# A layer norm's turn split over two chunks, finer parts in the last chunk, and one joint tail

### What is the reference?

```python
rhat = edge_vec / (jnp.linalg.norm(edge_vec, axis=-1, keepdims=True) + 1e-12)
Y1 = SQ3 * rhat
emb = _radial_embedding(edge_length)               # 8 gaussians
h = jax.nn.silu(emb @ mlp_w0 + mlp_b0)
h = jax.nn.silu(h @ mlp_w1 + mlp_b1)
w = (h @ mlp_w2 + mlp_b2).reshape(-1, 4, MUL)      # MUL = 32
ss, vv = xs[senders], xv[senders]                  # projected node features, gathered
m0 = w[:, 0] * ss
m1 = w[:, 1][:, :, None] * ss[:, :, None] * Y1[:, None, :]
m2 = w[:, 2][:, :, None] * vv
m3 = w[:, 3] * (jnp.einsum('emc,ec->em', vv, Y1) / SQ3)
msg = segment_sum(..., receivers)                  # of all four
x = _layernorm(x + msg @ W_out / ..., axis=-1)     # (x - m) / sqrt(v + 1e-5)
```

### What does the change do?

A turn of the layer norm is spread over two chunks: VectorE takes the statistics at the end of a chunk (`begin_rows`), ScalarE the square root at the beginning of the next, ahead of the edges' square root, and VectorE finishes it between the next chunk's halves (`finish_turn`). Turns begin at chunk 16 and none begins in the last chunk, so 95 tiles are done in turns and 3 in the tail. The last chunk's first half is worked in two parts, so that the odd tiles that it doesn't have are left out, and its second half in three parts instead of two. The tail's three tiles are loaded by one DMA and share one square root and one reciprocal. SyncE reads the two flags before the last window is stored instead of after it.

```diff
-LAG = 18
-EARLY = CHUNKS - LAG
+LAG = 16
+EARLY = CHUNKS - LAG - 1
-END_PARTS = ((0, 8, 2), (8, HALF_V, 2))
+LAST_PARTS = (((0, 8, 1), (8, HALF_V, 2)), ((0, 8, 2), (8, 12, 2), (12, HALF_V, 2)))
...
 # SyncE, chunk
-                if norms:
-                    sp.wait_ge(turn_ln[4], c - LAG + 1)
-                    sp.dma_start(out[bass.ds((c - LAG) * P, P), :], ln_out[b][:, :]).then_inc(ln_saved[b], 16)
+                if norms and from_chunk(at, LAG + 1) and has_next(at):
+                    save_turn(c - LAG - 1, 1 - b)
 # SyncE, end
-            save_window(CHUNKS - 1, *windows(CHUNKS - 1, 1))
+            window, = windows(CHUNKS - 1, 1)
+            save_turn(EARLY - 1, (EARLY - 1) % 2)
...
+            sp.wait_ge(flag_ready, 1)
+            flags = [sp.value_load(flag[0:1, i:i + 1], min_val=0, max_val=P) for i in range(2)]
+            save_window(CHUNKS - 1, window)
...
-            for i in range(TAIL):
-                row = (EARLY + i) * P
-                sp.dma_start(ln_in[i][:, :], node_sum[row:row + P, :]).then_inc(tail_loaded, 16)
+            sp.dma_start(tail_in[:, :, :],
+                         node_sum[EARLY * P:NODE_TILES * P, :].rearrange("(t p) f -> p t f", p=P))\
+              .then_inc(tail_loaded, 16)
...
 # ScalarE, chunk
+                if norms and from_chunk(at, LAG + 1):
+                    deviation(turn_ln, c - LAG - 1)
                 if has_next(at):
                     edge_norms(c + 1)
...
-                if norms:
-                    deviation(turn_ln, c - LAG)
                 if has_next(at, 2):
                     cast_rows(*after(k, b, 2), None if at is None else at + 2)
...
 # VectorE, chunk
                 messages(k, b, at, 0)
-                if norms:
-                    turn = 2 * k + b - LAG
-                    dve.wait_ge(ln_loaded[b], 16 * (k - LAG // 2 + 1))
-                    if from_chunk(at, LAG + 2):
-                        dve.wait_ge(ln_saved[b], 16 * (k - LAG // 2))
-                    normalize(ln_in[b], ln_out[b], turn_ln, turn)
                 if at == CHUNKS - 1:
                     add_window(at - 1)
+                elif norms and from_chunk(at, LAG + 1):
+                    finish_turn(k, b)
                 messages(k, b, at, 1)
-                if from_chunk(at, 1) and at != CHUNKS - 1:
-                    add_window(2 * k + b - 1)
+                if at == CHUNKS - 1:
+                    finish_turn(k, b)
+                else:
+                    if norms:
+                        dve.wait_ge(ln_loaded[b], 16 * (k - LAG // 2 + 1))
+                        begin_rows(ln_in[b], turn_ln, 2 * k + b - LAG)
+                    if from_chunk(at, 1):
+                        add_window(2 * k + b - 1)
...
 # VectorE, tail
-            dve.wait_ge(tail_loaded, 16 * TAIL)
+            stats, variance, deviation, inverse, result = tail_ln
+            dve.wait_ge(tail_loaded, 16)
             for i in range(TAIL):
-                normalize(ln_in[i], ln_out[i], tail_ln, i)
+                nc.vector.bn_stats(tail_stat[:, i, :], tail_in[:, i, :]).then_inc(stats, 1)
+            dve.wait_ge(stats, TAIL)
+            for i in range(TAIL):
+                nc.vector.bn_aggr(tail_mv[:, i, :], tail_stat[:, i, :]).then_inc(stats, 1)
...
+            nc.vector.reciprocal(tail_rs[:, :], tail_sd[:, :]).then_inc(inverse, 1)
+            dve.wait_ge(inverse, 1)
+            for i in range(TAIL):
+                nc.vector.tensor_scalar(tail_out[:, i, :], tail_in[:, i, :], tail_mv[:, i, 0:1], tail_rs[:, i:i + 1],
+                                        ALU.subtract, ALU.mult).then_inc(result, 1)
```

More of the change, by code:

```diff
@@ L39 @@
 SHARING = CHUNKS // 2 - 2
-LAG = 18
-EARLY = CHUNKS - LAG
+LAG = 16
+EARLY = CHUNKS - LAG - 1
 TAIL = NODE_TILES - EARLY
-END_PARTS = ((0, 8, 2), (8, HALF_V, 2))
-assert 2 * LAST_B <= HALF_V and CHUNKS % 2 == 0 and NODE_GROUPS % RING == 0 and LAG % 2 == 0
+LAST_PARTS = (((0, 8, 1), (8, HALF_V, 2)), ((0, 8, 2), (8, 12, 2), (12, HALF_V, 2)))
+assert 2 * LAST_B <= 8 and CHUNKS % 2 == 0 and NODE_GROUPS % RING == 0 and LAG % 2 == 0
 def spread(ap, axis, n):
@@ L193, in build @@
         flag = sb("flag", [1, 2], I32)
-        ln_in = [sb(f"ln_in{b}", [P, P]) for b in range(TAIL)]
-        ln_out = [sb(f"ln_out{b}", [P, P]) for b in range(TAIL)]
+        ln_in = [sb(f"ln_in{b}", [P, P]) for b in range(2)]
+        ln_out = [sb(f"ln_out{b}", [P, P]) for b in range(2)]
+        tail_in = sb("tail_in", [P, TAIL, P])
+        tail_out = sb("tail_out", [P, TAIL, P])
+        tail_stat = sb("tail_stat", [P, TAIL, 6])
+        tail_mv = sb("tail_mv", [P, TAIL, 2])
+        tail_var = sb("tail_var", [P, TAIL])
+        tail_sd = sb("tail_sd", [P, TAIL])
+        tail_rs = sb("tail_rs", [P, TAIL])
         ln_stat = sb("ln_stat", [P, 6])
@@ L259, in build @@
         unit_ready = sem("unit_ready")
-        end_gathered = sem("end_gathered")
+        end_gathered = [sem(f"end_gathered{i}") for i in range(len(LAST_PARTS[1]) - 1)]
         rows_free = sem("rows_free")
@@ L311, in each_chunk @@
                 body(k, 1, None, False)
-            with eng.Fori(LAG // 2, CHUNKS // 2 - 2) as k:
+            for c in range(LAG, LAG + 2):
+                body(c // 2, c % 2, c, True)
+            with eng.Fori(LAG // 2 + 1, CHUNKS // 2 - 2) as k:
                 body(k, 0, None, True)
@@ L487, in save_window, with save_turn @@
                 sp.dma_start(window, new_sum[:, :]).then_inc(window_saved, 16)
+            def save_turn(turn, half):
+                sp.wait_ge(turn_ln[4], turn + 1)
+                sp.dma_start(out[bass.ds(turn * P, P), :], ln_out[half][:, :]).then_inc(ln_saved[half], 16)
             def chunk(k, b, at, norms):
                 c = 2 * k + b
-                if norms:
+                if norms and has_next(at):
                     sp.dma_start(ln_in[b][:, :], node_sum[bass.ds((c - LAG) * P, P), :]).then_inc(ln_loaded[b], 16)
@@ L523, in chunk @@
                 sp.dma_start(old_sum[:, :], window).then_inc(window_read, 16)
+            for half in range(2):
+                sp.sem_inc(ln_saved[half], 16)
             each_chunk(sp, chunk)
-            save_window(CHUNKS - 1, *windows(CHUNKS - 1, 1))
-            sp.wait_ge(window_saved, 16 * CHUNKS)
[L530 to L534, removed]
+            window, = windows(CHUNKS - 1, 1)
+            save_turn(EARLY - 1, (EARLY - 1) % 2)
+            for half in range(2):
+                sp.wait_ge(left_saved[half], 16 * CHUNKS // 2)
+                sp.wait_ge(ln_saved[half], 16 + 16 * ((EARLY + 1 - half) // 2))
+            sp.wait_ge(flag_ready, 1)
+            flags = [sp.value_load(flag[0:1, i:i + 1], min_val=0, max_val=P) for i in range(2)]
+            save_window(CHUNKS - 1, window)
+            sp.wait_ge(window_saved, 16 * CHUNKS)
+            with sp.If(flags[0] > 0):
                 with sp.Fori(0, EDGE_TILES) as i:
@@ L546, in _ @@
                     sp.sem_inc(tile_done, 1)
-            with sp.If(sp.value_load(flag[0:1, 1:2], min_val=0, max_val=P) > 0):
+            with sp.If(flags[1] > 0):
                 with sp.Fori(0, EARLY) as i:
@@ L562, in _ @@
                 sp.wait_ge(tail_ln[4], i + 1)
-                sp.dma_start(out[row:row + n, :], ln_out[i][0:n, :]).then_inc(tail_saved, 16)
+                sp.dma_start(out[row:row + n, :], tail_out[0:n, i, :]).then_inc(tail_saved, 16)
             sp.wait_ge(tail_saved, 16 * TAIL)
@@ L624, in chunk @@
                             continue
-                        at_end = at == CHUNKS - 1 and h == 1 and v - HALF_V >= END_PARTS[1][0]
+                        part = sum(v - h * HALF_V >= v0 for v0, _, _ in LAST_PARTS[1][1:])
+                        at_end = at == CHUNKS - 1 and h == 1 and part > 0
                         pool.indirect_dma_start(rows[b][h][:, v - h * HALF_V, :], None, table[:, :],
                                                 bass.IndirectOffsetOnAxis(ap=idx[b][:, v:v + 1], axis=0))\
-                            .then_inc(end_gathered if at_end else gathered[b][h], 16)
+                            .then_inc(end_gathered[part - 1] if at_end else gathered[b][h], 16)
             each_chunk(pool, chunk)
@@ L769, in sum_messages @@
                         continue
-                    if ends_in_parts and v - HALF_V == END_PARTS[1][0]:
-                        pe.wait_ge(msg_ready, 2 * c + h + 2)
+                    for part, (v0, _, _) in enumerate(LAST_PARTS[1]):
+                        if ends_in_parts and part > 0 and v - HALF_V == v0:
+                            pe.wait_ge(msg_ready, 2 * c + h + part + 1)
                     s = v % 2
@@ L1026, in _ @@
                     deviation(again_ln, i)
-            for i in range(TAIL):
-                deviation(tail_ln, i)
+            act.wait_ge(tail_ln[1], 1)
+            nc.scalar.activation(tail_sd[:, :], tail_var[:, :], ACT.Sqrt).then_inc(tail_ln[2], 1)
         @block.vector
@@ L1189, in messages @@
                 n = 2 * c + h
```

(51 more changed lines are left out.)

### What does the profiler show before the change?

One profiled execution on the slowest core, in us unless ns is written; L12 is line 12 of the kernel. 1 busy time (PEld: TensorE's weight loads), 2 busy tenths in 40 slices (PEclk: granted clock), 3 DMA queues, 4 the chain that ended last, 5 costly groups with the idle time before them and its releaser, 6 DMA issues. The chain is left out here.

```text
span 3942.5 us, 71709 instructions
## 1 busy us (share of the span) xinstructions
PE 3078.0 (78%) x15508; PEld 2005.4 (51%) x15508; DVE 2659.9 (67%) x6621; ACT 1545.5 (39%) x2549; POOL 2902.8 (74%) x3087
## 2 busy tenths in 40 slices
PE   6777777777878787778788777878787787878777
PEld 5554444544555555455555555545454554555454
DVE  5665665666666767676666777667666766766677
ACT  3332333344344434444443444444334444433443
POOL 3777777777777777777777777777777777777774
PEclk8998898899998999898898999999899999999899
DMA  7222222222222222222222222222222222222221
GB/s 224 61 59 60 61 61 56 63 64 64 63 62 63 64 65 65 64 65 62 62 65 64 64 64 65 64 63 65 64 65 64 65 64 63 65 64 65 64 65 52
DMA packets 264472, 264.09 MB, mean 67 GB/s; under 512 B 117911, under 2 KB 215138, under 8 KB 264274
## 3 DMA queue, kind: packets, MB, share of 16 engines
q0 software_dynamic: 98272, 201.46, 19.9%
q1 hardware_dynamic: 151488, 55.12, 5.6%
q10 hardware_dynamic: 14642, 6.85, 0.6%
HBM read 241.32 MB, written 28.21 MB: 68 GB/s over the span
## 5 line engine op out<-in xcount | busy, mean ns | idle before, releaser
L626 POOL DMA_INDIRECT rows<-projected,idx x3071 | 2898.2, 944 | 989.5 <-issue 921.3
L773 PE MATMUL win_ps<-msg,one_hot 128*64 128x256 f32 x6250 | 868.5, 413 | 0.0
L946 ACT ACTIVATE h<-hid_ps,bias 128x448 f32<-128x448 f32 x896 | 555.9, 633 | 670.7 <-PE hid_ps L733 379.0
L752 PE MATMUL w_ps<-w_diag,h 128*128 128x256 f32 x3136 | 811.2, 379 | 0.0
L733 PE MATMUL hid_ps<-h,w_diag 128*128 128x448 f32 x896 | 539.9, 690 | 340.3 <-ACT h L946 340.3
L1221 DVE TENSOR_TENSOR msg<-w_ps,rows 128x256 f32<-128x256 f32 (+1 forms) x896 | 344.4, 384 | 656.9 <-PE w_ps L752 656.9
L729 PE MATMUL hid_ps<-emb,w_groups 128*128 128x224 f32 x1792 | 498.2, 443 | 319.1 <-DVE emb L1145 302.4
L773 PEld LDWEIGHTS win_ps<-msg,one_hot 128*64 128x64 f32 x6250 | 423.5, 145 | 560.3 <-issue 423.5
L752 PEld LDWEIGHTS w_ps<-w_diag,h 128*128 128x128 f32 x3136 | 579.8, 191 | 107.5
L729 PEld LDWEIGHTS hid_ps<-emb,w_groups 128*128 128x128 f32 x1792 | 412.6, 241 | 414.5 <-issue 353.3
L748 PE MATMUL w_ps<-b_rows,ones_bf 128*128 128x512 bf16 (+1 forms) x896 | 317.7, 355 | 178.5 <-DVE msg L1230 173.1
(11 more groups left out here) (128 smaller groups left out, 2396.4 us busy)
## 6 DMA issues: line engine op xcount, KB each, us to landing
stage<-projected SPq DMA_DIRECT2D x6048, 0.5 KB
rows<-projected,idx POOLq DMA_INDIRECT x3071, 2.5
stage<-projected ACTq DMA_DIRECT2D x864, 0.5 KB
old_sum<-node_sum SPq DMA_DIRECT2D x112, 64.0 KB
node_sum<-new_sum SPq DMA_DIRECT2D x112, 64.0 KB
ln_in<-node_sum SPq DMA_DIRECT2D x98, 64.0 KB, 1.9
node_sum<-in_x SPq DMA_DIRECT2D x1, 6250.0 KB, 22.9
out_nodes<-ln_out SPq DMA_DIRECT2D x97, 64.0 KB
```

The source lines that it names most:

```text
L626: pool.indirect_dma_start(rows[b][h][:, v - h * HALF_V, :], None, table[:, :], bass.IndirectOffsetOnAxis(ap=idx[b][:, v:v + 1], axis=0))\
L752: last = nc.tensor.matmul(bank[:, 2 * P * j:2 * P * (j + 1)], h2[b][:, t * P:(t + 1) * P], w2_diag[:, :], start=False, stop=j == len(pairs ...
L773: last = nc.tensor.matmul(win_ps[s * WINDOW:(s + 1) * WINDOW, 0:MSG], one_hot[b][:, v, :], msg[h][:, v - h * HALF_V, 0:MSG], start=v < 2, ...
L946: nc.scalar.activation(to[:, i * HCOL:(i + 1) * HCOL], hid_ps[n % 2][:, 0:HCOL], ACT.Silu, bias=bias01[:, layer:layer + 1]).then_inc(hid_c ...
```

### How long did it take before?

| | before |
|---|---|
| median of 3 runs | 3935.97 us (3934.89 to 3936.07) |
| profiled execution | 3944.28 us, span 3942.5 us |
| TensorE busy | 3078.0 us (78%) |
| VectorE busy | 2659.9 us (67%) |
| ScalarE busy | 1545.5 us (39%) |
| GpSimd busy | 2902.8 us (74%) |
| indirect gathers (L626) | 3071, 944 ns each |
| mean granted TensorE clock | 0.914 |

### Did it help?

New time over old: 0.9972, so close to no change.

| | before | after |
|---|---|---|
| median (12 runs each) | 3938.16 us (3934.02 to 3948.16) | 3930.10 us (3919.44 to 3935.52) |
| ratio, 95% interval | | 0.9972 (0.9962 to 0.9983) |
| profiled execution, span | 3944.28 us, 3942.5 us | 3929.88 us, 3928.1 us |
| ScalarE busy | 1545.5 us | 1284.5 us |
| GpSimd busy | 2902.8 us | 2902.9 us |

The change is faster by 0.28%, about 11 us by the ratio (7 to 15 us by its interval); the medians are 8.1 us apart. The two profiled executions are 14.4 us apart; the one of before lies 6 us above the median of its timed runs, so the two traces overstate the gain.

A forecast was written before the change was run, and what follows sets the result against it. The prediction took GpSimd's gathers to set the pace in the body, held up only by VectorE's index cast. From 3936 us it took 7 (loop), 5.5 (end) and 2 (earlier entry), giving 3921.5 us, range 3910 to 3931.

The forecast's parts named there:

- 7 us were given to the loop: In the body: of at most 12 us in the gathers' waits for the index cast, 7 us would be won.
- The 2 us for an earlier entry: At the last chunks: a faster loop lets VectorE enter them earlier, 2 us added to the gain.
- 1.28 us less at silu: Before silu's layer 1 in every chunk: silu's table load, 1.28 us, leaves, outweighing 0.8 us of added statistics.
- the gain comes through silu: In the loop: VectorE waits 615 us for TensorE's weights, TensorE for ScalarE's silu; moving the square root removes table loads there.
- The 0.8 us of statistics ahead of the index cast: On VectorE in the loop: about 0.8 us of statistics now precedes the index cast, a cost against the gain.
- the rival of 3968 us: In the loop: silu stays held by row loads, 0.8 us hits GpSimd in half of 95 chunks; slower given 0.05.
- The end, 5.5 us: At the kernel's end: joint norms, one load, early flags and a smaller first half together give 5.5 us.
- The norms: At the end: four layer norms in a row take 6.2 us, three together about 3.2, so 3 us less.
- the single load: At the end: one load in place of four, of which the last is awaited, gives about 1 us.
- the flags: At the end: the flags read before the last store give about 0.5 us.
- The smaller first half of the last chunk: In the last chunk: its smaller first half gives about 1 us.
- The bound of 12 us: In the body: gathers wait 26.2 us for the index cast, 14.1 plain issue, so at most 12 us winnable.

### Why was the prediction right in sum, and where its steps were not?

The time was put at 3921.5 us (3910 to 3931), 14.5 us below before; measured were 3930.1 us, about 11 us below by the ratio. The direction and the place were right, and the forecast gain was about a third too large. The steps:

**The gain sits in the loop, with the turn's split, and that was right.** 7 us were given to the loop and 2 to an earlier entry into the last chunks. The main cause of the measured gain is the split of the turn: alone, with the old end, it took 3927.28 us, ratio 0.9974 (0.9965 to 0.9983), as much as the whole change (0.9972). It lets GpSimd's gathers run on. Their waits for the index cast, which were the measure of it, fell from 26.2 to 7.7 us in the trace, and 2400 gathers of the loop took 3000.6 us in place of 3006.8, and 2998.9 with the split alone: 6 to 8 us, close to the 7.

**The 2 us for an earlier entry did not come.** From the last gather to the last addition the trace took 20.2 us before and 23.4 after. The two traces differ instead by 7.3 us in a stretch that no term named, where the turns begin (209.2 us before, 201.9 after, for the 160 gathers up to the 601st); the earlier first turn alone does not explain it, as kernels with the old start took 202.3 to 209.7 us there.

**What sets the loop was named only in part.** The prediction said that GpSimd's gathers set the pace and that VectorE is late because of TensorE and silu. The runs show more of the circle: SyncE's queue issues the row loads and the fetched rows, ScalarE casts the loaded rows, runs silu's layer 1 and makes the offsets, and SyncE waits for these. With one store of 0.4 us per chunk taken from SyncE's queue, and the layer norm left as it was, the kernel took 3923.35 us, ratio 0.9929 (0.9906 to 0.9951), and none of the 2400 gathers was held. So this queue is on the loop that sets the time. That the split turn gains by shortening the same circle fits, but is argued and not shown: silu's layer 1 ended 0.2 us earlier in a pair of chunks with the change (8.41 against 8.61 us after the senders' load), and yet a kernel where only the square root was left out had it as early (8.42) and was not faster.

**"1.28 us less at silu" was mis-sized.** Silu's layer 1 did begin 1.4 us earlier, but ended 0.2 us earlier on average: over 41 pairs TensorE's mean granted clock in the stretch around it was 0.79 after the change, against 0.93 before, and 0.93 with the square root put back. The Trainium skill, page "ScalarE: Activation LUTs", section "Table sets: the hidden batching unit", advises to group functions by table set, as the change does with its two square roots. The trace agrees in the number of table loads, 525 before and 339 after, and the runs bear it out: with the square root alone put back between silu's layers the ratio was 0.9996 (0.9986 to 1.0006), so the loop's gain was lost.

**That the gain comes through silu was too simple.** With the turn's square root left out, so that no table was loaded between silu's layers, and VectorE's turn still between the halves, the kernel took 3941.64 us, ratio 1.001 (1.000 to 1.0019). There VectorE's wait for the tile's load grew from 166 to 279 us. That this wait is what ate the gain is argued, not shown: the gathers were held less than before (5 times against 9 in the 2400), and TensorE's mean clock was lower in every run, 0.901 to 0.905 against 0.911 to 0.916, and what that cost was not tried.

**The 0.8 us of statistics ahead of the index cast did not show as a cost**, so the rival of 3968 us did not come, though its condition did: silu stayed held by the row loads, for which ScalarE waited 1128 us in place of 336. VectorE's wait for weights grew from 615 to 868 us, so it had the time to spare.

**The end, 5.5 us, was nearly right in the trace, with its terms mis-sized.** From the last addition to the end 15.2 us became 10.1. The norms gave 3.7 us (6.2 to 2.6, predicted 3), the single load 0.7 (3.5 to 2.8 us from issue to first use, predicted 1), the flags 1.2 (3.1 to 1.9 us from store to load, predicted 0.5); the wait after the last norm grew by 0.4. The smaller first half of the last chunk gave 0.4 us of the 1 expected: VectorE finished it earlier, but TensorE then needs 3.2 us for its sums and holds the rest, as the chain that ended last shows after the change (start us, us):

```profile
3907.53 3.17 PE win_ps L790 x20
...
3912.42 3.18 PE win_ps L790 x14
```

The finer parts of the second half won nothing for the same reason. The end alone was timed at 0.9993 (0.9983 to 1.0004), which holds its 4 us but does not show them. Nor do they show between the whole change and the split alone: in the trace the end is 2.9 us shorter with the whole change (10.1 against 12.9), but the way from the last gather to the last addition was 7.5 us longer (23.4 against 15.9), more than any part of the end. A total near the forecast is here in part luck.

**The bound of 12 us came from one trace.** The runs of the kernel before span 3928 to 3965 us over three sessions, and its profiled execution was 6 us above its median. What can be won from such waits differs from one execution to the next.

Still open: how much of the gain each half of the split turn has, since each alone showed none in the times; the intervals are about as wide as the parts. The earlier start of the turns is not the main cause: with the first turn at chunk 18 again, the ratio was 0.9967 (0.9951 to 0.9984). A few us of it are not excluded.

### What carries over to other kernels?

When an engine that paces a kernel waits a little for another, follow that circle through every queue before sizing a gain, the DMA-issuing engine's too: here 0.4 us per chunk off SyncE's queue was worth at least as much as the rearranged layer norm. Put a side job with another activation table beside a function that has its table: here, back between silu's layers, it cost the loop's gain (ratio 0.9996 in place of 0.9972). Work earlier on one engine is worth only what the next one does with it: here silu began 1.4 us earlier and ended 0.2 us earlier, at a lower granted clock of TensorE. And when a few us are at stake, count how often the pacing engine is held, since one execution can differ from the next by as much.

### What did the runs show of the hardware?

- Where silu's layer 1 was reached 1.4 us sooner, TensorE's granted clock was lower: over 41 pairs of chunks the stretch around it ran at a mean of 0.79 of 2.4 GHz in place of 0.93, and never at 1.00 throughout; in the pair shown it was 0.72, and 1.00 with the reload. The kernels without the reload (0.78 to 0.80) all had it so, and those with it (0.93) did not.
- In the loop without turns SyncE stood 4.8 to 5.7 us at the head of each pair of chunks, in every kernel that had the leftover store (3.2 to 3.4 us without it), and a pair took 72 to 73 us on average; in the loop with turns that gap was under 1 us and a pair took 68.5 to 69 us. What it is was not tried.
